# Window attention in front of an audio tower: local scores in three column groups, one edge product per batch, another order of the first stages

**Trace summary.** The page is one execution under the profiler, slowest core; times in us unless marked ns, Lnnn a source line. Parts: engine busy times, 40 slices in busy tenths (PEclk is TensorE's granted clock), DMA queues, the critical chain, the costliest instruction groups (busy, mean ns, idle before and its releaser), DMA issues.

```text
span 201.9 us, 3338 instructions
## 1 busy us (share of the span) xinstructions
PE 181.7 (90%) x1087; PEld 102.3 (51%) x1087; DVE 131.8 (65%) x392; ACT 118.6 (59%) x236; POOL 63.2 (31%) x84
## 2 busy tenths in 40 slices
PE   6999899699987999999999997999979796999971
PEld 6544385387765465647466544544624362444420
DVE  4499677686296553857755697668779658543661
ACT  0587593453366687476666666377584549366530
POOL 4000004006029900163008032631856513135351
PEclk9999999999799999999999999699999999699997
DMA  4234148000000000000000003915900294059201
GB/s 119 67 66 96 18 101 196 0 3 2 0 3 0 0 0 3 0 3 0 3 0 0 2 0 85 215 21 136 171 3 0 47 223 82 12 121 212 48 0 38
DMA packets 17027, 10.58 MB, mean 52 GB/s; under 512 B 11380, under 2 KB 16628, under 8 KB 17010
## 3 DMA queue, kind: packets, MB, share of 16 engines
q1 hardware_dynamic: 16530, 10.34, 24.3%
q10 hardware_dynamic: 480, 0.03, 0.2%
HBM read 9.51 MB, written 0.86 MB: 51 GB/s over the span
## 4 chain that ended last, share of the span: by engine, by line
PE 65%; DVE 17%; ACT 7%; issue 5%; DMA 2%; ACTq 1%; POOL 1%; POOLq 0%; DVEq 0%
PE ps L1314 10%; PE ps L1322 8%; PE ps L1212 8%; PE ps L1239 8%; PE ps L1224 7%; PE ps L1044 5%; DVE ts L669 3%; PE ps L1096 3%; PE ps L1273 3%; PE ps L1099 2%; PE ps L1155 2%; DMA tokb<-in_L_tok_b 2%; DVE n L722 2%; PE ps L1265 2%; DVE st L555 2%
## 5 line engine op out<-in xcount | busy, mean ns | idle before, releaser
L990 ACT ACTIVATE ts<-ps,b1s 128x378 f32<-128x378 f32 x64 | 31.9, 577 | 15.8 <-PE ps L1314 15.7
L669 DVE CUSTOM_DVE_ANT_0 ts<-ps,hankel 126x742 f32<-126x742 f32 x24 | 22.3, 929 | 23.9 <-PE ps L1212 23.8
L1314 PE MATMUL ps<-nS,w1s 64*128 64x378 f32 x128 | 27.9, 522 | 2.6 <-ACT ts L990 2.6
L935 ACT ACTIVATE xT<-ts,nmax 126x742 f32<-126x742 f32 x24 | 21.9, 910 | 12.8 <-DVE nmax L669 12.8
L1322 PE MATMUL ps<-ts,w2s 128*64 128x378 f32 x128 | 24.6, 507 | 0.0
L1224 PE MATMUL ps<-ident,xT 126*126 126x126 f32 x144 | 20.8, 282 | 2.3 <-ACT pT L943 2.3
L943 ACT ACTIVATE pT<-ps 126x378 f32<-126x378 f32 x48 | 20.5, 478 | 3.8 <-PE ps L1224 3.5
L1212 PE MATMUL ps<-kS,qk 64*126 64x372 f32 x96 | 22.4, 538 | 0.3
L1224 PEld LDWEIGHTS ps<-ident,xT 126*126 126x126 f32 x144 | 16.0, 143 | 11.3 <-issue 5.9
L370 POOL TENSOR_TENSOR ln<-ln,half_neg 126x6 f32<-126x6 f32 (+1 forms) x3 | 5.5, 1845 | 50.4 <-DVE ln L567 50.4
L1239 PE MATMUL ps<-pT,vals 126*64 126x378 f32 x96 | 19.5, 517 | 1.1 <-DVE vals L610 1.1
(11 more groups left out here) (170 smaller groups left out, 301.5 us busy)
## 6 DMA issues: line engine op xcount, KB each, us to landing
gb<-gate_rows SPq DMA_DIRECT2D x8, 378.0 KB, 6.9
qk<-gate_rows SPq DMA_DIRECT2D x8, 378.0 KB, 6.4
xT<-in_x_columns SPq DMA_DIRECT2D x2, 375.0 KB, 3.6
hankel<-table_ext SPq DMA_DIRECT2D x1, 675.3 KB
xr<-in_x SPq DMA_DIRECT2D x4, 157.5 KB
out<-h SPq DMA_DIRECT2D x4, 157.5 KB
w1s<-in_L_ffn_W SPq DMA_DIRECT2D x2, 256.0 KB
w2s<-in_L_ffn_W SPq DMA_DIRECT2D x1, 256.0 KB
```

The costliest lines, as they stand in the source:

```text
L669: nc.vector.tensor_tensor_reduce(out=sc[:, i % 2, :].rearrange("p (h m) -> p h m", h=2), in0=s, in1=bias, scale=-1.0, scalar=BIG, op0=ALU. ...
L935: nc.scalar.activation(pr[:, i % 2, 0:NW], sc[:, i % 2, :], ACT.Exp, bias=nmax[:, i % 2:i % 2 + 1], scale=-1.0, accum_out=rsum[:, i:i + 1] ...
L990: nc.scalar.activation(ge[:, k % RG, :], ps[:, k % 4, 0:HALF], ACT.Gelu, bias=b1s[:, k % E:k % E + 1]).then_inc(gelu_done, 1)
L1314: mm(ps[:, k % 4, 0:HALF], w1s[rows, e, :], nS[rows, b, HALF * hf:HALF * hf + HALF], start=True, stop=True).then_inc(up_mm, 1)
```

**Starting point.**

- time, median of 3 runs: 203.29 us (201.55 to 203.53)
- the profiled execution: 203.71 us
- its span: 201.9 us
- TensorE busy: 181.7 us (90%)
- VectorE busy: 131.8 us (65%)
- ScalarE busy: 118.6 us (59%)
- GpSimd busy: 63.2 us (31%)
- chain that ended last, by engine: PE 65%, DVE 17%, ACT 7%, issue 5%

**Computes.**

```python
# token stage: a window of 9 rows around each of the NW = 742 output rows
x_win, x_ctr = x[:, idx], x[:, 4:4 + 742]              # x is (4, 750, 64) f32
key = einsum('nwsc,cu->nwsu', x_win, W_key); qry = einsum('nwc,cu->nwu', x_ctr, W_qry)
score = einsum('nwsu,u->nws', tanh(qry[:, :, None, :] + key + b), v)
h = einsum('nwsc,nws->nwc', x_win, softmax(score, axis=2))
# attention over 742 rows, one head of 64 channels
q, k, v = split(layernorm(layernorm(h)) @ qkv_w + qkv_b, 3)
a = softmax(q @ k.T + rel_bias) * scale
h = h + layernorm((a @ v) @ proj_w + proj_b)
# 8 experts, the best two per row
h = h + sum_e cw[:, e] * (gelu(layernorm(h) @ W1[e] + b1[e]) @ W2[e] + b2[e])
```

**Patch.** The scores of the token stage go to three groups of 32 output columns, each over 252 positions (two tiles), where two groups of 64 over 378 were; the copy takes 96 x 252 elements and two transposes follow where three did. The weights beyond a tile's own rows go to a matrix of their own (`aw_next`), with one transpose for all tiles; one product with `xE` (45 rows: nine next rows of each of five tiles, zero outside the own tile) serves all edges of a batch. `xE` is made by GpSimd from eight new transfers ahead of the table's. Tanh is taken by single offsets in all chunks. `stay_warm` matmuls, whose result nothing reads, are placed between the chunks. The orders of the queues change around the first attention scores.

```diff
-            sp.dma_start(scalec[:, :], bass.AP(scale.tensor, 0, [[0, 128], [1, 1]])).then_inc(foldw_in, 16)
-            sp.dma_start(projb[:, 0, :], bass.AP(proj_b.tensor, 0, [[0, P], [1, C]])).then_inc(foldw_in, 16)
...
+            for b in range(B):
+                for first, row, n in ((1, 0, 3), (2, 3, 2)):
+                    sp.dma_start(x_next[WIN * row:WIN * (row + n), b, :],
+                                 bass.AP(xrow.tensor, (b * L + first * P) * C, [[PAIR * C, n], [C, WIN], [1, C]])
+                                 ).then_inc(xnext_in, 16)
...
+            sp.dma_start(scalec[:, :], bass.AP(scale.tensor, 0, [[0, 128], [1, 1]])).then_inc(foldw_in, 16)
+            sp.dma_start(projb[:, 0, :], bass.AP(proj_b.tensor, 0, [[0, P], [1, C]])).then_inc(foldw_in, 16)
...
+            nc.gpsimd.memset(xE[:, :, :, :], 0.0).then_inc(mask_step, 1)
...
+            pool.wait_ge(xnext_in, 2 * B * 16)
+            for b in range(B):
+                nc.gpsimd.tensor_tensor(xE[0:NX, b, :, :].rearrange("p (m k) c -> p m k c", k=2),
+                                        x_next[:, b, :].unsqueeze(1).unsqueeze(2).to_broadcast([NX, NT // 2, 2, C]),
+                                        own[:, :, :].rearrange("p k m -> p m k").unsqueeze(3)
+                                        .to_broadcast([NX, NT // 2, 2, C]), ALU.mult).then_inc(xE_set, 1)
...
+                e = es[:, j, :, :].rearrange("p (u b) r -> p b u r", b=2)[:, h, :, :]
+                groups = P // WIN
                 nc.vector.tensor_tensor(
                     aw[:, :, :].rearrange("p (u b) (g r) -> p b u g r", b=2, r=WIN)[:, h, :, :, :],
-                    es[:, j, :, :].rearrange("p (u b) r -> p b u r", b=2)[:, h, :, :].unsqueeze(2)
-                    .to_broadcast([P, NT, GROUPS_T, WIN]),
-                    band[:, :, :].unsqueeze(1).to_broadcast([P, NT, GROUPS_T, WIN]), ALU.mult).then_inc(aw_done, 1)
+                    e.unsqueeze(2).to_broadcast([P, NT, groups, WIN]),
+                    band[:, 0:groups, :].unsqueeze(1).to_broadcast([P, NT, groups, WIN]), ALU.mult)
+                nc.vector.tensor_tensor(
+                    aw_next[EDGE:P, h, :].rearrange("p (u r) -> p u r", r=WIN), e[EDGE:P],
+                    band[EDGE:P, groups, :].unsqueeze(1).to_broadcast([NE, NT, WIN]), ALU.mult).then_inc(aw_done, 1)
 
...
-            add_chunk(4, 0)
             window_softmax(0)
-            add_chunk(4, 1)
             window_weights(0)
             window_sums(0)
             window_weights(1)
             nc.vector.memset(pr[:, :, NW:NP], 0.0).then_inc(edge_set, 1)
-            add_chunk(4, 2)
-            add_chunk(5, 0, 1)
+            add_chunk(4)
+            weights()
+            add_chunk(5, 0)
             first_rows(0)
             first_moments(0, 1)
+            add_chunk(5, 1)
+            weights_out()
+            first_normalize()
             add_chunk(5, 2)
-            weights()
-            first_normalize()
-            weights_out()
             first_rows(1)
+            queries_out(0)
             window_softmax(1)
-            window_weights(2)
-            window_sums(1)
-            queries_out(0)
-            window_weights(3)
+            values_folded()
             dve.wait_ge(hankel_in, 16)
...
             scores(0)
+            window_weights(2)
+            window_weights(3)
+            window_sums(1)
+            scores(1)
             first_moments(1, 1)
-            scores(1)
-            first_rows(2)
-            values_folded()
             for n in range(B * NT):
                 if n >= GT and n % GT == 0:
                     weight_sums(n // GT - 1)
                 if n + 2 < B * NT:
                     scores(n + 2)
                 if n == 0:
-                    first_rows(3)
+                    first_rows(2)
                     values_biased(0)
                 if n == 1:
+                    first_rows(3)
                     first_moments(2, 2)
                     weights_split()
...
-                for r0, r1 in ((0, RC),) if k < WHOLE else ((r, r + 1) for r in range(lo, hi)):
-                    act.wait_ge(sum_dve, RC * k + r1)
-                    t = ts[:, k % TS, r0:r1, :]
+                for r in range(lo, hi):
+                    act.wait_ge(sum_dve, RC * k + r + 1)
+                    t = ts[:, k % TS, r, :]
                     nc.scalar.activation(t, t, ACT.Tanh).then_inc(tanh_w, 1)
...
-                nc.scalar.activation(frow[:, :], ps[:, 2 * j, 0:HALF], ACT.Copy).then_inc(f_copied, 1)
+                nc.scalar.activation(frow[0:3 * VW, 0:PAIR], ps[0:3 * VW, 2 * j, 0:PAIR], ACT.Copy).then_inc(f_copied, 1)
...
-                nc.scalar.activation(awE[0:TAIL, n, 0:4, EDGE:P], ps[0:TAIL, t, HALF:HALF + 4 * NE]
-                                     .rearrange("p (i n) -> p i n", n=NE), ACT.Copy)
-                nc.scalar.activation(awE[0:TAIL, n, 4, EDGE:P], ps[0:TAIL, t + 1, HALF:HALF + NE],
-                                     ACT.Copy).then_inc(awT_ev, 1)
+                nc.scalar.activation(awE[0:NX, n, EDGE:P], ps[0:NX, t, HALF:HALF + NE], ACT.Copy).then_inc(awT_ev, 1)
...
             tanhs(0)
             tanhs(1)
+            tanhs(2)
+            scores_out(0)
+            tanhs(3, 0, 1)
+            window_exp(0)
+            tanhs(3, 1, 3)
+            weights_up(0)
+            weights_up(1)
             act.wait_ge(prep_mm, 3)
             nc.scalar.activation(wvt[:, :], ps[0:C, 3, 64:64 + C], ACT.Copy).then_inc(prep_act, 1)
-            tanhs(2)
-            scores_out(0)
-            tanhs(3, 0, 2)
-            window_exp(0)
-            tanhs(3, 2, 3)
-            weights_up(0)
-            weights_up(1)
             tanhs(4)
-            tanhs(5)
-            scores_out(1)
+            tanhs(5, 0, 2)
             rows_out(0)
-            window_exp(1)
+            tanhs(5, 2, 3)
             act.wait_ge(prep_dve, 5)
             keys_out(0)
-            weights_up(2)
-            weights_up(3)
+            scores_out(1)
+            window_exp(1)
...
             probs(0)
+            weights_up(2)
+            weights_up(3)
...
-            def window_scores(k):
+            def window_scores(k, *places):
                 j, q = k // (WIN // RC), k % (WIN // RC)
                 if k == 0:
                     pe.wait_ge(prep_dve, 2)
-                for r in range(RC):
+                for r in places or range(RC):
                     res = RC * q + r
-                    if r == 0 or k >= WHOLE:
-                        pe.wait_ge(tanh_w, tanhs_until(k, r))
-                    for h in range(2):
-                        c0 = HALF * h + TAIL - res
-                        ins = mm(ps[C * h:C * h + C, 2 * j, 0:HALF], v9[:, res, :], ts[:, k % TS, r, c0:c0 + HALF],
+                    pe.wait_ge(tanh_w, tanhs_until(k, r))
+                    for g in range(3):
+                        c0 = PAIR * g + TAIL - res
+                        ins = mm(ps[VW * g:VW * g + VW, 2 * j, 0:PAIR], v9[:, res, :], ts[:, k % TS, r, c0:c0 + PAIR],
                                  start=res == 0, stop=res == WIN - 1)
-                ins.then_inc(f_mm, 1)
+                if r == RC - 1:
+                    ins.then_inc(f_mm, 1)
...
-                for i in range(NT // 2):
-                    ins = tp(ps[0:P, 4, 128 * i:128 * i + 128], frow[:, P * i:P * i + P], ident[:, :])
+                for i in range(2):
+                    ins = tp(ps[0:P, 4, 3 * VW * i:3 * VW * i + 3 * VW], frow[0:3 * VW, P * i:P * i + P],
+                             ident[0:3 * VW, 0:3 * VW])
                 ins.then_inc(fT_mm, 1)
...
-                for i in range(NT - 1):
-                    o = ps[0:TAIL, t + i // 4, HALF + NE * (i % 4):HALF + NE * (i % 4) + NE]
-                    ins = tp(o, aw[EDGE:P, tile(i), P:P + TAIL], ident[EDGE:P, EDGE:P])
-                ins.then_inc(awT_mm, 1)
+                tp(ps[0:NX, t, HALF:HALF + NE], aw_next[EDGE:P, hf, 0:NX], ident[EDGE:P, EDGE:P]).then_inc(awT_mm, 1)
...
                 for i in range(NT):
-                    last = i == NT - 1
-                    ins = mm(ps[0:P, OUT[b], C * i:C * i + C], awT[:, hf, i, :], xr[0:P, j, i, hf, :], start=True,
-                             stop=last)
-                    if not last:
-                        ins = mm(ps[0:P, OUT[b], C * i:C * i + C], awE[:, hf, i, :], xr[0:P, j, i + 1, hf, :],
-                                 start=False, stop=True)
-                ins.then_inc(tok_mm, 1)
+                    mm(ps[0:P, OUT[b], C * i:C * i + C], awT[:, hf, i, :], xr[0:P, j, i, hf, :], start=i == 0,
+                       stop=False)
+                pe.wait_ge(xE_set, b + 1)
+                mm(ps[0:P, OUT[b], 0:(NT - 1) * C], awE[:, hf, :], xE[:, b, 0:NT - 1, :].rearrange("p i c -> p (i c)"),
+                   start=False, stop=True).then_inc(tok_mm, 1)
...
             keys_queries(0)
             keys_queries(1)
-            stay_warm(1, 4)
+            stay_warm(1, 2)
```

(88 more changed lines are left out.)

**Estimate beforehand.** Bound: a VectorE, ScalarE and TensorE hand-over chain up to the first attention scores, or TensorE itself behind them. Terms -2.0 - 1.5 + 0.5 = -3.0 us gave 200.3 us, range 197.8 to 203.0.

**Effect.** Change in run time: +2.8%.

| | before | after |
|---|---|---|
| median | 203.22 us (201.55 to 203.53, 4 runs) | 213.27 us (207.92 to 219.15, 4 runs) |
| ratio, 95% interval | | 1.0275 [1.017, 1.038] |
| profiled execution, its span | 203.71 us, 201.9 us | 217.55 us, 215.8 us |
| TensorE busy | 181.7 us | 190.2 us |
| VectorE busy | 131.8 us | 133.0 us |

The change made the kernel slower. Two of the four runs (217.55 us, the profiled one, and 219.15 us) had a mean granted clock of 0.92 and 0.905 and stay out of the ratio. The other two took 207.92 and 208.99 us at 0.976 and 0.968. The profiled execution of the kernel before took 203.71 us at 0.969, so some 5 us need another cause than the clock.

The account below looks back on a forecast made before the run.

Parts of the forecast that it names:

- TensorE is busy 14.40 of 14.40 us, so whatever leaves its queue leaves the time.: 41.3 to 55.7 us, before the change: TensorE is always busy; savings on batches 2 and 3 there give 2.0 us.
- The first attention scores come 1.5 us earlier.: Chain up to 41.3 us: start moves about 1 us, window_up of batch 2 gives 1, second score copy takes half back.
- Given back: 0.5 us: Between the first attention scores: VectorE now does values_folded and both 1.0 us weight products, costing 0.5 us.
- Each window product and its edge transposes save 1.0 us.: Per batch on TensorE: window product 0.8 us less, five edge transposes made one 0.2 us less.
- The local scores keep their 756 columns and gain nothing.: Local score products on TensorE: 756 columns per offset stay, so no gain by themselves.
- The loop behind runs as before.: Loop behind the first attention scores: unchanged, adding nothing to the sum of -3.0 us.
- The way to the other side that was named: GpSimd's edge products wait for late transfers; first window product stands 3 to 4 us, end about 205 us; slower 0.08.

**Why the prediction was wrong.**

The forecast was 200.3 us, three less than before. The kernel took 213.27 us in the median, with a ratio of 1.0275 [1.017, 1.038]. The main cause is the new order of the queues around the first attention scores. With the new matrix products kept and the order of before restored, the kernel took 203.16 us (ratio 1.0016 [0.998, 1.005]); with the old products and only the new order it took 209.7 us (1.0315 [1.023, 1.040]), and its two runs at a mean clock of 0.985, 208.5 and 208.7 us, stood 5 us above the middle of those of the kernel before at 0.983 and 0.984. The move that puts the weights of batches 2 and 3, with their transposes and copies, behind the first exponential, made alone in the old order, took 207.74 us where 203.16 stood without it. Of the difference between the profiled executions 3.3 us had arisen by the start of the last attention pass and 1.9 us behind it, with a half-clock stretch there that is not shown to come from the move; the stretch around the moved work grew from 10.3 to 13.6 us as well. So its 4.6 us are not all waiting.

- **"TensorE is busy 14.40 of 14.40 us, so whatever leaves its queue leaves the time."** This step failed. It holds while the other engines feed TensorE as they did. The new order took the weights of batches 2 and 3 from the time before the scores, where VectorE had room, and put them behind the second softmax, the folding of the values and the first score operation. In the changed kernel TensorE stood 2.7 us for them and 1.0 us more ahead of pass 0 (which waits until ScalarE has copied both transposed matrices out), and was busy 10.2 of the same 14.4 us.
- **"The first attention scores come 1.5 us earlier."** They came later: VectorE took them up at 45.26 us, against 42.36 before. With the old products and the new order, at clock 1.00 all the way, it was 44.90: 2.5 us. I had counted the transposes moved out of the way, and only 0.5 us for what was put in it: the last third of the local scores, their copy, transposes and softmax and the folding of the values now stand between the projections and VectorE's work on the scores.
- **"Given back: 0.5 us" for VectorE's folding of the values and both weight products between the first scores.** Mis-sized most. With the old products and the new order VectorE began its operation on the scores of pass 0 2.5 us later than in the kernel before, that of pass 3 4.0 us later and that of pass 5 7.1. The step from 3 to 5 came from batch 3's window product, put one pass later: its row step and 2.6 us of moments stood on VectorE ahead of the scores of pass 4. Put back in pass 0 it shortened the distance between these two operations to 5.1 us (7.9 in kernels of the new order and new products where the clock was 1.00 there), but the passes ahead of it grew by 1.1 us, and the time did not fall in the runs (208.11 us at best); its profiled execution had a half-clock stretch of some 3 us behind the last pass, which may hide what it was worth.
- **"Each window product and its edge transposes save 1.0 us."** Mis-sized. Eleven pairs at 0.22 us are 2.4 us before; after, it was 1.96 us for a batch, and the edge transpose 0.15 in place of 0.23 us: 0.5 us less in all. The wide edge product takes 0.59 us, 0.3 us for each pass, where I had 0.3 us for both. I took them from a product of 64 outputs, of which two ran side by side; this one has 126.
- **"The local scores keep their 756 columns and gain nothing."** Wrong, to the other side. A chunk took 2.0 us before and 1.41 after: three column groups ran at once where two did. TensorE's work fell by 0.6 us in each of six chunks, but the chunks wait for ScalarE's tanh, and it for VectorE's sums (3.0 us of its idle time ended with them). The Trainium skill, "TensorE: Matmul & The Clock Gate", Part 3, has matmuls in different column groups run concurrently, with 2.38 times the speed for three of them. The durations here agree with the rule, and the gain is larger: 0.32 us for a pass of 378 columns with 128 outputs (8 unread matmuls, 16 passes, from 44.08 to 49.27 us), 0.166 with two groups, 0.078 for 252 columns with three. A pass of 252 columns alone would take 0.22 us by the first figure, 2.8 times as long as with three groups (an estimate).
- **"The loop behind runs as before."** It did from pass 5 on: 61.1 and 60.6 us from there to pass 23. The loss between passes 0 and 5 lies in its first passes.
- **The way to the other side that was named**, GpSimd's edge rows coming late, did not happen: they were ready at 26.64 us, and the product that needed them started at 28.29. The loss came in another way.

A granted clock of 0.50 made the profiled execution as long as 217.6 us (from 48.6 to 75.7 us TensorE was at 1.2 GHz), but it is not what sets the ratio. At a like mean clock the changed kernel took 207.92 us (0.976) and the kernel before 203.5 to 204.4 (0.978, four runs); with a filler of the length of the wait, runs at clock 0.984 took 206 us where the kernel before took 203.6 at 0.985. Not settled: how much of the loss is waiting and how much clock, for the moved weights above all; what the late second softmax costs by itself, which no run took back alone; and whether the new products gain at all, since a half-clock stretch of 7 to 10 us lay in both kernels that had them in the old order (203.16 and 203.77 us).

**What to carry to other kernels.**

An engine that is busy in all of a stretch bounds it only as long as the work that feeds it keeps its place; before moving work within VectorE's queue, list for each TensorE operation behind it what then stands ahead of its operand. Taking work off the busiest engine and a new order should be timed apart: here the first was worth nothing that could be measured and the second cost 5 to 6 us. Filling an idle stretch to hold the clock needs the filler's own duration from a row of the same shape.

**What the runs showed of the hardware.**

- The clock fell with TensorE busy as well as behind idle stretches: in the kernel before, it was busy without a gap from 44 to 52.6 us and then had 0.50 for 3.4 us. In the profiled execution of the changed kernel it stayed at 0.50 from 48.6 to 75.7 us though TensorE was busy for 18.3 of the 20 us from 50 to 70. With the old products in the same order it was 0.50 for only 3.4 us in that place. The kernel before, windows:

```profile
45.00:50.00 5.00, 5.00 (x40) 3.62 (x39) 2.90 (x9) 1.92 (x6) 3.62 (x3) 1.00 0.01 2
50.00:55.00 5.00, 5.00 (x34) 4.17 (x33) 1.58 (x4) 1.98 (x4) 0.00 (x0) 0.76 0.00 0
```

- With the new products in the old order and the gaps ahead of a half-clock stretch filled, the stretch began at 37.3 us in place of 26.8 and did not go.
- A product of 30 x 54 elements on VectorE took 0.75 us while GpSimd worked through its four edge products, and 0.21 us later, when GpSimd was idle:

```profile
22.86 0.75 DVE L567 TENSOR_TENSOR aw_next<-es,band 30x54 f32<-30x54 f32 x1
...
48.26 0.21 DVE L567 TENSOR_TENSOR aw_next<-es,band 30x54 f32<-30x54 f32 x1
```

The Trainium skill, "SBUF — State Buffer", section "SBUF: two separate sides", calls the port pair that these engines share an exclusive lock, for VectorE operations with two SBUF inputs against GpSimd operations that read SBUF. The two durations agree with it. The products of 126 x 756 elements show no such difference (0.95 and 0.94 us in the first stretch, 0.94 and 0.95 in the second), and no run moved the edge products to test it.
